# Softmax pass of a graph network: two-step chain, written out, without staged index copies

## The edit

Every step is written out (no hardware loop). The lags of the second half of the chain (`item_tops`, `turn`, `pick` on TensorE, `peaks`, `summits`, `node_values`, `edges`, `overs` on VectorE, `copy_turned`, `exponent`, `keep_peaks` on ScalarE) go from 2 to 3 and those of `messages`, `sums`, `widen`, `rescale` and `add` from 3 to 4, and all the queues' lists have a new order. GpSimd reads the indices from `src_row` itself in place of a copy that ScalarE staged, and waits for a slot by groups of four items. `member_b` has three buffers in place of two, and `cut` and `cut_back` are kept in BF16. The ring still holds four chunks. Elsewhere `u.s` becomes `u.at()`, which names the same buffers.

```diff
+def written_out(total, longest, step):
+    for n in range(total + longest):
+        step(Step(n, 0, 1))
...
-        member_b = M.sb("member_b", [P, 2, CHUNK, P], BF16)
+        member_b = M.sb("member_b", [P, 3, CHUNK, P], BF16)
...
         @block.gpsimd
         def _(pool):
-            def gather(u):
-                after(pool, staged, u)
-                after(pool, summed, u, R, per=PER_CHUNK)
-                pool.sem_inc(opened, 1)
-                for k in range(CHUNK):
-                    pool.indirect_dma_start(out=K.ring[:, u.s * CHUNK + k, 0:ROW1], out_offset=None, in_=table,
-                                            in_offset=bass.IndirectOffsetOnAxis(ap=index[:, u.s, k:k + 1], axis=0),
-                                            ).then_inc(gathered[u.s], 16)
-
-            pipeline(pool, N, R, 0, stages(N, (0, gather)))
+            for c in range(N):
+                for j in range(PER_CHUNK):
+                    reach(pool, summed, (c - R) * PER_CHUNK + j + 1)
+                    pool.sem_inc(opened, 1)
+                    for k in range(j * UNIT, (j + 1) * UNIT):
+                        at = c * CHUNK + k
+                        pool.indirect_dma_start(out=K.ring[:, c % R * CHUNK + k, 0:ROW1], out_offset=None, in_=table,
+                                                in_offset=bass.IndirectOffsetOnAxis(ap=K.src_row[:, at:at + 1], axis=0),
+                                                ).then_inc(gathered[c % R], 16)
...
-            def rows(u):
-                after_chunk(act, u, R)
-                nc.scalar.copy(index[:, u.s, :], items(K.src_row, u)).then_inc(staged, 1)
...
-            pipeline(act, N, R, 3, stages(
-                N, (0, rows), (3, widen(0)), (2, copy_scores), (3, widen(1)), (2, copy_starts), (3, widen(2)),
-                (2, copy_turned(0)), (3, widen(3)), (2, copy_turned(1)), (2, copy_own), (2, copy_turned(2)),
-                (2, copy_turned(3)), (1, inputs), (2, exponent), (2, keep_peaks)))
+            written_out(N, 4, stages(
+                N, (4, widen(0)), (3, copy_turned(0)), (4, widen(1)), (3, copy_turned(1)), (3, copy_turned(2)),
+                (3, copy_turned(3)), (4, widen(2)), (4, widen(3)), (3, exponent), (2, copy_scores), (2, copy_starts),
+                (2, copy_own), (1, inputs), (3, keep_peaks)))
...
             def item_tops(u):
                 after(pe, ends_ready, u, per=3)
+                after(pe, tops_chain, u.back(1), per=LINKS, upto=4)
+                pe.sem_inc(taken, 1)
...
-            pipeline(pe, N, R, 3, stages(
-                N, (3, sums(0)), (2, turn_scores), (2, turn(0)), (3, sums(1)), (2, turn_runs), (2, turn(1)),
-                (3, sums(2)), (2, item_tops), (2, turn(2)), (3, sums(3)), (2, turn(3)), (2, pick)))
+            written_out(N, 4, stages(
+                N, (3, item_tops), (3, turn(0)), (4, sums(0)), (3, turn(1)), (3, turn(2)), (3, turn(3)), (3, pick),
+                (4, sums(1)), (4, sums(2)), (4, sums(3)), (2, turn_scores), (2, turn_runs)))
...
             def members(u):
-                after(dve, widened, u, 2, per=PER_CHUNK)
+                after(dve, widened, u, 3, per=PER_CHUNK)
...
-            pipeline(dve, N, R, 3, stages(
-                N, (3, messages(0)), (3, messages(1)), (2, run_maxima), (3, rescale), (3, add(0)), (2, run_ends),
-                (3, messages(2)), (3, add(1)), (3, messages(3)), (2, peaks), (2, summits), (2, node_values),
-                (3, add(2)), (2, edges), (2, overs), (3, add(3)), (1, members)))
+            written_out(N, 4, stages(
+                N, (4, messages(0)), (4, messages(1)), (3, peaks), (3, summits), (3, node_values), (4, messages(2)),
+                (4, messages(3)), (3, edges), (3, overs), (4, rescale), (4, add(0)), (4, add(1)), (2, run_maxima),
+                (2, members), (2, run_ends), (4, add(2)), (4, add(3))))
...
-        self.cut, self.cut_back = (sb(n, [P, g.chunks, CHUNK + 1]) for n in ("cut", "cut_back"))
+        self.cut, self.cut_back = (sb(n, [P, g.chunks, CHUNK + 1], BF16) for n in ("cut", "cut_back"))
```

More of the change, by code:

```diff
@@ L1069, in softmax_items @@
         C, W = CHUNK * HEADS, HEADS * HZ
-        ADDS = CHUNK + 1
+        ADDS, LINKS = CHUNK + 1, 7
         gathered = [M.sem(f"gathered{s}") for s in range(R)]
         opened, taken = M.sem("opened"), M.sem("taken")
-        staged, begun, scores_ready, starts_out, own_ready, turned_out, exp_ready, widened, peak_kept = (
-            M.sem(n) for n in ("staged", "begun", "scores", "starts_out", "own", "turned_out", "exp", "widened", "kept"))
+        begun, scores_ready, starts_out, own_ready, turned_out, exp_ready, widened, peak_kept = (
+            M.sem(n) for n in ("begun", "scores", "starts_out", "own", "turned_out", "exp", "widened", "kept"))
         scores_turned, turned, run_back, tops_ready, picked, summed = (
@@ L1121, in softmax_items @@
         heads = lambda a: a.rearrange("p (h z) -> p h z", h=HEADS)
-        rows_of = lambda u, k, n, c0, c1: K.ring[:, u.s * CHUNK + k:u.s * CHUNK + k + n, c0:c1]
+        rows_of = lambda u, k, n, c0, c1: K.ring[:, u.at() % R * CHUNK + k:u.at() % R * CHUNK + k + n, c0:c1]
         items = lambda t, u: t[:, bass.ds(u.at(CHUNK), CHUNK)]
-        index = K.rows[:, :, :].rearrange("p (s j) k -> p s (j k)", s=R)
         block = ctx.enter_context(nc.Block())
@@ L1132, in after_chunk @@
         def after_chunk(eng, u, back=0):
[L1134 to L1137, removed]
+            v = u.at() - back
+            if v >= 0:
+                eng.wait_ge(gathered[v % R], 16 * CHUNK * (v // R + 1))
         @block.gpsimd
         def _(pool):
-            def gather(u):
-                after(pool, staged, u)
-                after(pool, summed, u, R, per=PER_CHUNK)
-                pool.sem_inc(opened, 1)
-                for k in range(CHUNK):
-                    pool.indirect_dma_start(out=K.ring[:, u.s * CHUNK + k, 0:ROW1], out_offset=None, in_=table,
-                                            in_offset=bass.IndirectOffsetOnAxis(ap=index[:, u.s, k:k + 1], axis=0),
-                                            ).then_inc(gathered[u.s], 16)
-            pipeline(pool, N, R, 0, stages(N, (0, gather)))
+            for c in range(N):
[7 more added lines that the diff above has]
+                                                ).then_inc(gathered[c % R], 16)
         @block.scalar
@@ L1164, in inputs @@
                 for j, t in enumerate((K.cut, K.cut_back)):
-                    nc.scalar.copy(cut_u[:, u.s % 2, j, :, :], bcast(t[:, bass.ds(u.at(), 1), :]
+                    nc.scalar.copy(cut_u[:, u.at() % 2, j, :, :], bcast(t[:, bass.ds(u.at(), 1), :]
                                    .rearrange("p a k -> p (a k)"), 1, HEADS))
-                nc.scalar.copy(run_part[:, u.s % 2, :, END, :], items(K.ends, u).unsqueeze(2)
+                nc.scalar.copy(run_part[:, u.at() % 2, :, END, :], items(K.ends, u).unsqueeze(2)
                                .broadcast_to([P, CHUNK, HEADS]))
-                nc.scalar.copy(by_kh(start_u[:, u.s % 2, :]), items(K.starts, u).unsqueeze(2)
+                nc.scalar.copy(by_kh(start_u[:, u.at() % 2, :]), items(K.starts, u).unsqueeze(2)
                                .broadcast_to([P, CHUNK, HEADS])).then_inc(begun, 1)
@@ L1174, in copy_scores @@
                 after(act, scores_turned, u, 2)
-                nc.scalar.copy(by_kh(score_u[:, u.s % 2, :]), rows_of(u, 0, CHUNK, W, W + HEADS)).then_inc(scores_ready, 1)
+                nc.scalar.copy(by_kh(score_u[:, u.at() % 2, :]), rows_of(u, 0, CHUNK, W, W + HEADS)).then_inc(scores_ready, 1)
             def copy_starts(u):
@@ L1179, in copy_starts @@
                 after(act, run_ready, u, 2)
-                nc.scalar.copy(starts_t[:, u.s % 2, :], bank_run[0:C, P:2 * P]).then_inc(starts_out, 1)
+                nc.scalar.copy(starts_t[:, u.at() % 2, :], bank_run[0:C, P:2 * P]).then_inc(starts_out, 1)
             registers = {}
             def copy_own(u):
-                registers[0] = chunk_blocks(mybir.EngineType.Activation, u)
+                registers[u.at() % 2] = chunk_blocks(mybir.EngineType.Activation, u)
                 after(act, picked, u, 2)
                 for k in range(CHUNK):
-                    last = nc.scalar.copy(node_u[:, u.s % 2, k, 0:TOPMOST, :].rearrange("p j h -> p (j h)"),
-                                          node_own[:, bass.ds(registers[0][k], 1), :, :].rearrange("p a j h -> p (a j h)"))
+                    last = nc.scalar.copy(node_u[:, u.at() % 2, k, 0:TOPMOST, :].rearrange("p j h -> p (j h)"),
+                                          node_own[:, bass.ds(registers[u.at() % 2][k], 1), :, :].rearrange("p a j h -> p (a j h)"))
                 last.then_inc(own_ready, 1)
@@ L1196, in keep_peaks @@
                     after(act, peak_kept, u, per=CHUNK, upto=k)
-                    nc.scalar.copy(K.peak[:, bass.ds(registers[0][k], 1), :].rearrange("p a h -> p (a h)"),
```

(67 more changed lines are left out.)

## The program it belongs to

```python
h = (x @ W).reshape(n, HEADS, C)
a_s = jnp.einsum('nhc,hc->nh', h, att_src)
a_d = jnp.einsum('nhc,hc->nh', h, att_dst)
e = jax.nn.leaky_relu(a_s[src] + a_d[dst], NEG_SLOPE)
m = jax.ops.segment_max(e, dst, num_segments=n)
p = jnp.exp(e - m[dst])
z = jax.ops.segment_sum(p, dst, num_segments=n)
alpha = p / (z[dst] + EPS_SOFTMAX)
msg = h[src] * alpha[:, :, None]
out = jax.ops.segment_sum(msg, dst, num_segments=n)
```

## Where the time went without the edit

| | before |
|---|---|
| median of 3 runs | 6355.06 us (6350.36 to 6355.61) |
| profiled execution, its time | 6353.83 us |
| its span in the trace | 6352.0 us |
| softmax pass in the trace | from 1368 us to about 2645 us |
| granted TensorE clock in 1700 to 2300 us | 0.64 |
| busy in 1700 to 2000 us (of 300 us) | GpSimd 198.2, VectorE 191.7, ScalarE 137.4, TensorE 136.7 |
| gathers in 1700 to 2000 us | 209, or 13.1 chunks |

### One profiled run, no edit

One profiled execution on the slowest core, in us unless ns is written; L12 is line 12 of the kernel. 1 busy time (PEld: TensorE's weight loads), 2 busy tenths in 40 slices (PEclk: granted clock), 3 DMA queues, 4 the chain that ended last, 5 costly groups with the idle time before them and its releaser, 6 DMA issues. The chain is left out here.

```text
span 6352.0 us, 123672 instructions
## 1 busy us (share of the span) xinstructions
PE 3158.1 (50%) x16357; PEld 2604.6 (41%) x16358; DVE 3282.9 (52%) x10401; ACT 1290.4 (20%) x4996; POOL 4170.2 (66%) x4632
## 2 busy tenths in 40 slices
PE   4666666764444444303444447544444484444441
PEld 3656665534444434203333334343333343333331
DVE  5666666646666666773333336543333343333334
ACT  1434443434444444310000003200000020000000
POOL 3777777447766666347777774577777707777773
PEclk9887778656666666555555557755555595555555
DMA  2222122112222222111222222312222241222221
GB/s 61 53 53 53 52 52 52 31 32 56 53 50 50 49 49 50 31 40 51 54 55 55 55 54 95 114 51 55 55 54 55 53 170 51 55 55 54 54 54 42
DMA packets 228795, 358.43 MB, mean 56 GB/s; under 512 B 107537, under 2 KB 148900, under 8 KB 228212
## 3 DMA queue, kind: packets, MB, share of 16 engines
q0 software_dynamic: 132256, 274.73, 17.0%
q1 hardware_dynamic: 82268, 74.12, 3.4%
q10 hardware_dynamic: 13688, 4.21, 0.3%
HBM read 290.61 MB, written 62.12 MB: 56 GB/s over the span
## 5 line engine op out<-in xcount | busy, mean ns | idle before, releaser
L1056 PE MATMUL bank<-ring,member 128*128 x5280 | 1351.5, 437 | 1948.9 <-SPq L1021 1246.9
L1056 PEld LDWEIGHTS bank<-ring,member 128*128 128x128 f32 x5280 | 1162.9, 324 | 2137.2 <-issue 2137.2
L760 POOL DMA_INDIRECT ring<-rel_table,rel_tile x1614 | 1541.3, 955 | 673.4 <-issue 450.1
L985 DVE TENSOR_TENSOR acc<-acc,bank 128x128 f32 x2640 | 756.8, 287 | 1867.0 <-PE bank L1056 1496.1
L1146 POOL DMA_INDIRECT ring<-soft_table,row_numbers x880 | 845.2, 961 | 397.5 <-issue 266.1
L760 POOL DMA_INDIRECT ring<-in_x,src_tile x832 | 806.8, 970 | 257.6 <-issue 248.5
L760 POOL DMA_INDIRECT ring<-gin_table,src_tile x807 | 772.3, 957 | 262.4 <-issue 224.7
L1274 PE MATMUL bank<-ring,member 128*128 128x132 f32 x1760 | 419.0, 412 | 625.5 <-ACT member L1212 481.8
L1274 PEld LDWEIGHTS bank<-ring,member 128*128 128x128 f32 x1760 | 369.6, 306 | 644.2 <-issue 544.4
L820 DVE TENSOR_TENSOR member<-col,node 128x512 f32<-128x512 f32 x660 | 455.1, 690 | 45.6 <-issue 44.8
L946 PE MATMUL bank<-own,attn_member_t 128*128 x1760 | 337.3, 351 | 282.9 <-SPq L770 223.9
(11 more groups left out here) (272 smaller groups left out, 4433.3 us busy)
## 6 DMA issues: line engine op xcount, KB each, us to landing
ring<-rel_table ACTq DMA_DIRECT2D x3328, 0.5 KB
ring<-rel_table SPq DMA_DIRECT2D x3072, 0.5 KB
ring<-gin_table ACTq DMA_DIRECT2D x1664, 0.5 KB
ring<-rel_table,rel_tile POOLq DMA_INDIRECT x1614
rel_table<-gin_nodes_rows SPq DMA_DIRECT2D x49, 512.0 KB, 2.6
rel_table<-rel_nodes_rows SPq DMA_DIRECT2D x49, 512.0 KB, 2.6
ring<-gin_table SPq DMA_DIRECT2D x1536, 0.5 KB
ring<-soft_table,row_numbers POOLq DMA_INDIRECT x880
```

The costliest lines, as they stand in the source:

```text
L760: pool.indirect_dma_start(out=K.ring[:, slot, 0:D], out_offset=None, in_=table, in_offset=bass.IndirectOffsetOnAxis(ap=index[:, at:at + 1] ...
L985: nc.vector.tensor_tensor(into, into, banks[u.s % 2][:, k * P:(k + 1) * P], ALU.add).then_inc(added, 1)
L1056: last = nc.tensor.matmul(banks[u.s % 2][:, k * P:(k + 1) * P], K.member[:, u.s, k, :], at_slot(K, slot[k], D), start=True, stop=True)
```

## Timing with the edit

New time over old: 1.0185, so slower.

| | before | after |
|---|---|---|
| median | 6355.34 us (4 runs) | 6472.83 us (4 runs, 6467.26 to 6475.10) |
| ratio to before, 95% interval | | 1.0185 [1.0167, 1.0203] |
| span of the profiled execution | 6352.0 us | 6472.7 us |
| first and last scan of running maxima (`run_maxima`) | 1397.8, 2621.3 us | 1394.6, 2727.4 us |
| one step, from these (54 steps) | 22.66 us | 24.68 us |

The kernel is 117.5 us slower. Of the 120.7 us between the two spans, 113.6 lie ahead of that first GpSimd instruction behind the pass: 54 steps x 2.02 = 109.3 in the steady part and 7.5 in the drain, less 3.2 by which the first scan comes earlier. The other 7 us lie in the two relation passes, whose gathers run from first to last for 2208.3 us after and 2200.8 before.

The account below looks back on a forecast made before the run. The prediction took a loop through the engines, not the gathers, to bound the softmax pass. 54 steps x (23.8 - 22.6) = +65 us, about -5 for first steps, +10 to drain: together +70, 6425 us, range 6375 to 6470.

Parts of the forecast that it names:

- the drain: End of the softmax pass: one more step to drain costs about 10 us.
- What set the pace: Softmax pass, 22.57 us a looped step: a loop through the engines, not GpSimd's gathers (20.0 us), sets the pace.
- The main cause: TensorE: sums(2) and sums(3) wait for add(0) until 10.8 us, turn_scores stands behind; ScalarE copies the starts at 15.2.
- The second link named: ScalarE after the starts: copy_own 2.6 us, inputs 0.7, keep_peaks 4.8, widen(0) 0.7; next sums(0) at 24.2.
- The step that failed: New softmax step: 24.2 us along the lists, taken as 23.8 because some weight loads last 1.1 us, not 1.8.
- Two links: From sums(0): round trips of 1.3 us each put edges at 6.3 us; add(0) ends, freeing sums(2), at 10.8.
- The step before: Softmax step of the kernel before: 22.6 us in the sum, from a looped step of 22.57 us.
- The start: Beginning of the softmax pass: the first steps without sums save about 5 us.
- VectorE's wait ahead of the scan: VectorE's wait for the starts, 4.5 us a step before, stays at about 4, now ahead of run_maxima.
- its wait ahead of `edges`: VectorE in the softmax pass: a new wait of about 1.3 us a step ahead of edges.
- The way to the other side: Softmax pass: slack lets gathers set the pace at 20.0 us; up to 120 us less, near 6235; faster 0.17.
- the gain that the forecast credited to written-out steps: Softmax pass: written-out steps spare register arithmetic, 21.7 us for such a step before; already in the durations used.

## Review

### Why the direction was right and the size too small

**What set the pace.** The forecast said that the gathers do not set it and that dropping the staged index copies brings nothing unless the loop through the engines gets shorter. (ScalarE made such a copy of each chunk's indices before GpSimd could gather its rows.) That holds for the whole change: GpSimd's 131.4 us of waiting for those copies were replaced by 105.4 us of waiting for the sums that free its slots.

**The main cause** of the 117.5 us is that a step of the softmax pass lasts 24.68 us in place of 22.66, since the new TensorE list puts `turn_scores` (the two short transposes that give ScalarE the scores and starts of a later chunk) behind sums(2) and sums(3) (the second half of an older chunk's sums by node). These wait for add(0) and add(1) on VectorE (which add the first half of them to the accumulator), which stand behind the whole second half of another chunk's chain. This was named beforehand and is shown: ScalarE idled 372.2 us for the turned starts, and with `turn_scores` alone moved ahead of sums(2) that wait fell to 43.3 us and the kernel from 6472.8 to 6336.6 us. The second link named, ScalarE's copies `keep_peaks` standing late, just ahead of the cast `widen(0)` that the next sums wait for, is real but smaller: with them alone moved ahead of the copy of the starts the kernel took 6417.3 us. In the kernel before, `turn_scores` followed sums(0) directly, and ScalarE had the starts 2.6 us after sums(0) began; after, 15.8 us. Before:

```profile
1912.48 1.82 PEld L1274 LDWEIGHTS bank<-ring,member 128*128 128x128 f32 x8 [8.14 <-issue]
...
1915.08 0.26 ACT L1180 COPY soft_starts_t<-bank 64x128 f32<-64x128 f32 x1 [2.16 <-PE bank L1233]
```

After:

```profile
1895.20 1.82 PEld L1275 LDWEIGHTS bank<-ring,member 128*128 128x128 f32 x8 [4.49 <-DVE ring L1378]
...
1910.99 0.26 ACT L1179 COPY soft_starts_t<-bank 64x128 f32<-64x128 f32 x1 [7.10 <-PE bank L1232]
```

**The step that failed** is the length of a step, "so I take 23.8 us". Adding up durations along the new lists, from one sums(0) to the next, gave 24.2; I took 0.4 off because "some sums run at the higher clock". The trace has 24.68. The clock went the other way, from 0.64 to 0.54 granted. In one step of the changed kernel the eight weight loads of each group of sums take 1.82 us, and none the 1.1 us that I counted on; from 1700 to 2300 us, 11 of 776 of these loads are short ones (under 0.25 us, where most take 0.34), and before 148 of 832. The other 0.5 us lies in the adding up itself. Two links were read too short: VectorE's `edges` begin 6.65 us after sums(0), not 6.3, as a round trip of a transpose and its copy takes 1.35 us, and from there to sums(2) it is 4.87 us, not 4.5. The links behind them were 0.2 us shorter than read.

Of the 48 us between the 6425 forecast and the 6472.8 measured, 44 lie in this term (54 steps cost 109 us and not 65), and 7 in the two relation passes behind the softmax pass, which were in no term; from these go 1 us of the start and drain and 3 us by which the medians differ less than the profiled spans. So the time came out 2.8 us above the range of 6375 to 6470, and without the 7 us, whose cause is open, it would have come out inside. The step of 23.8 us would have been wrong all the same.

**The step before** was put at 22.6 us, after one looped step of 22.57 us. The mean of the 54 steps is 22.66, so the term is right, but by luck: over ten whole turns of the loop a step lasts 23.0 us in the mean, every fourth 24.7 to 25.3 and the others 21.8 to 22.7, and the last four written-out steps last 21.2 to 21.7.

**Smaller terms.** The start was put at -5 us and the drain (the steps behind the last scan) at +10 us; they were -3.2 and +7.5. VectorE's wait ahead of the scan was put at about 4 us a step and was 181.5/55 = 3.3; its wait ahead of `edges` was put at 1.3 us and was 177.6/55 = 3.2. VectorE waits there while other engines run links of the closed chain, so neither wait adds to it.

**The way to the other side** (GpSimd at 20.0 us a chunk, near 6235 us) was not open even with the order mended. With `turn_scores` moved, GpSimd never waited for another engine and still needed 22.2 us a chunk, since gathers took 1.09 us in the mean and not the 0.96 of before, with 0.30 us between two. And the gain that the forecast credited to written-out steps, 0.9 us, is there: with the old lags and orders the rest of the change gave 6288.8 us, 63 us under the kernel before, at 21.44 us a step. How that splits between written-out steps, direct indices and slots freed by four items was not tried. The trace of the kernel before points at the loop: with the staged copies still in, its last four written-out steps last 21.5 us in the mean, and the 40 looped steps of ten turns 23.0; 40 x 1.5 = 60 us, an estimate from the two. Each time the loop turns, ScalarE sits idle for 2.5 us ahead of its first instruction, which is the index copy, and GpSimd waits for that:

```profile
2072.87 0.20 ACT L1158 COPY row_numbers<-src_row 128x16 int32 x1 [2.63 <-issue]
...
2073.98 0.94 POOL L1146 DMA_INDIRECT ring<-soft_table,row_numbers  x1 [4.77 <-ACT row_numbers L1158]
```

### What to carry to other kernels

When a chain is spread over more steps of a software pipeline, what counts is the longest closed walk through the in-order queues, not the number of steps: write down, for each engine, what each stage stands behind, and follow it once round. A short stage that starts a chain (two transposes here) must not stand behind long stages that wait for another engine; moving that one stage gave back 136 us. Price the walk with the durations at the lower of the clocks seen in the stage, and give no credit for faster ones in a new order: here the share of fast weight loads fell from 148 of 832 to 11 of 776. Where the steps run in a hardware loop, measure over whole turns: a looped step here lasts 21.8 to 22.7 us, but 24.7 to 25.3 where the loop turns.

### What the runs showed of the hardware

Gathers and one-hot builds met. VectorE's `members`, four tensor_tensor instructions on operands in SBUF, take 2.46 us back to back. In the changed kernel a gather issued into them took far more than the usual 0.94 us:

```profile
1911.62 2.46 DVE L1407 TENSOR_TENSOR soft_member_b<-col,node 128x512 bf16<-128x512 f32 x4
...
1912.15 2.75 POOL L1151 DMA_INDIRECT ring<-soft_table,src_row  x1 [0.30 <-issue]
```

It ends 0.8 us after the builds. From 1700 to 2300 us there are 24 gathers over 2 us (2.3 to 3.5), one for each step, and each ends 0.82 us after the last of the four builds. With the old lists and lags, written out, there are none in the same window, and those that meet the builds take from 0.94 to 1.46 us. One of the longest there:

```profile
1920.89 2.49 DVE L1407 TENSOR_TENSOR soft_member_b<-col,node 128x512 bf16<-128x512 f32 x4
1921.52 1.46 POOL L1151 DMA_INDIRECT ring<-soft_table,src_row  x1 [0.30 <-issue]
```

It ends 0.3 us after the fourth build begins (they begin 0.6 us apart), with that build still running. All gathers issued there in the first 1.2 us of the builds end 0.3 us after the start of the third or of the fourth. So they seem to be let through between two builds there, and in the new order only behind the last.

The Trainium skill, "SBUF — State Buffer", section "Who interferes with whom", says that a VectorE instruction with two SBUF inputs contends with a GpSimd instruction that reads SBUF, and its section "Summary: rules for kernel authors" that the second one to issue is then fully blocked until the first finishes. The builds have two inputs in SBUF and a gather reads its indices there. That a gather is held agrees with it; that it is held through several builds in a row, 2.75 us here, is more than one instruction, and the gathers that passed through the same builds in 0.94 us under the old order do not agree. What in the order makes the difference was not tried. In the changed kernel this costs nothing, since GpSimd waits for sums later in the step; with `turn_scores` moved it is part of what sets the pace.

The clock did not follow busy time in a simple way. TensorE was busy 141.6 of 300 us at a granted clock of 0.54 in the changed kernel, and 144.9 of 300 us at 0.65 with the old order written out:

```profile
1700.00:2000.00 300.00, 144.91 (x1159) 130.79 (x1159) 205.53 (x670) 144.51 (x658) 228.39 (x236) 0.65 0.24 56
```

With `turn_scores` moved it stayed at 0.54, with TensorE busy for 153.7 of 300 us, though the step was 2.45 us shorter. So the slower clock came with the new order, but it is not what separates 6472.8 from 6336.6 us.
